# The third image channel is loaded through GpSimd's queue, the image rows are laid out anew, and the filter preparation moves behind the first images

### What is the reference?

```python
def tok(X, W, b, class_token, pos_embed):      # X: 64 images x 3 channels x 224 x 224, patches of 28 x 28
    patches = X.reshape(B, C, 8, 28, 8, 28).transpose(0, 2, 4, 1, 3, 5).reshape(B, 64, 2352)
    tokens = einsum('bpi,hi->bph', patches, W) + b          # hidden width 128
    return concatenate([cls, tokens], axis=1) * pos_embed   # 65 tokens per image
...
h = tok(x, ...)
h = h + attn(layernorm(h), W_proj, W_filt)     # three stages of causal convolution along the tokens, with gates
h = h + ffn(layernorm(h), switch_w, switch_b, expert_w, expert_b)   # 16 experts, top 1, with a capacity
```

### What does the change do?

- The image rows lie on 88 partitions instead of 84: the third channel on partitions 4 to 31, the first two alternating on 32 to 87, and partitions 0 to 3 are a gap that is set to zero once for each half of each slot (one by VectorE, three by GpSimd). The patch weights are ordered to match.
- SyncE issues the transfers of channels one and two (16 a group), GpSimd those of channel three (8 a group) and those of the expert weights.
- The raw projection and filter weights are prepared in the part of h that groups 2 to 7 write later, and no longer in the second slot; only the patch weights are left there. Group 1 is loaded when the patch weights are turned.
- The preparation of filters and projection on VectorE, ScalarE and TensorE comes behind the first units of images; the last patch weight columns are copied just before they are needed.
- The patch weights' transfer is issued ahead of the constants'.

```diff
 TOK = NP * NP
 SEQ = TOK + 1
 ROWS = C * PATCH
+LOW = P // 4 - PATCH
+TOP = P // 4 + 2 * PATCH
...
         x_raw = arena[:, 0:2 * XG].rearrange("p (s n) -> p s n", s=2)
-        a0 = XG
-        w_raw = arena[:, a0:a0 + ROWS * PATCH]; a0 += ROWS * PATCH
-        wp_raw = arena[:, a0:a0 + 4 * HID]; a0 += 4 * HID
-        wp_mid = arena[:, a0:a0 + 4 * HID]; a0 += 4 * HID
...
-        f_rows = arena[:, a0:a0 + ST * RHO].rearrange("p (i r) -> p i r", i=ST); a0 += ST * RHO
-        w_rows = arena[:, a0:a0 + ROWS * PATCH]; a0 += ROWS * PATCH
-        assert a0 <= 2 * XG
+        w_raw = arena[:, XG:XG + ROWS * PATCH]
+        w_rows = arena[:, XG + ROWS * PATCH:XG + (ROWS + TOP) * PATCH]
+
+        later = h[:, 2 * GT:NG * GT]
...
+        wp_raw = later[:, a0:a0 + 4 * HID]; a0 += 4 * HID
...
+        f_rows = later[:, a0:a0 + ST * RHO].rearrange("p (i r) -> p i r", i=ST); a0 += ST * RHO
+        assert a0 <= later.shape[1]
...
-        def load_images(eng, g, slot):
-
-            for i in range(GI):
-                for c in range(C):
-                    eng.dma_start(
-                        x_raw[c:ROWS:C, slot, i * XI:(i + 1) * XI].rearrange("p (h w) -> p h w", h=NP),
-                        x_src[g * GI + i, c]).then_inc(images_loaded[slot][2 * i // GI], 16)
-
-        X_LOADED = GI // 2 * C * 16
+        def load_images(eng, g, half, channels, loaded):
+
+            for i in range(half * GI // 2, (half + 1) * GI // 2):
+                to = x_raw[:, g % 2, i * XI:(i + 1) * XI].rearrange("p (h w) -> p h w", h=NP)
+                for c in channels:
+                    rows = to[LOW:P // 4] if c == C - 1 else to[P // 4 + c:TOP:2]
+                    eng.dma_start(rows, x_src[g * GI + i, c]).then_inc(loaded[g % 2][half], 16)
+
+        BY_SYNC, BY_GPSIMD = (0, 1), (2,)
+        X_LOADED = GI // 2 * 16
...
+        def zero_gap(eng, slot, half):
+
+            eng.memset(x_raw[0:LOW, slot, half * XG // 2:(half + 1) * XG // 2], 0.0).then_inc(gap_zeroed[slot][half], 1)
+
...
+        def wait_for_copies(eng, g):
+
+            copied = units_until(g) * NPC
+            eng.wait_ge(mains_ready, copied)
+            eng.wait_ge(extras_by_scalar, extras_before(copied, False))
+            eng.wait_ge(extras_by_vector, extras_before(copied, True))
...
         def wait_for_images(eng, g, t0, t1):
             for half in range(t0 // HT, t1 // HT):
-                eng.wait_ge(images_loaded[g % 2][half], (g // 2 + 1) * X_LOADED)
+                eng.wait_ge(images_loaded[g % 2][half], (g // 2 + 1) * X_LOADED * len(BY_SYNC))
+                eng.wait_ge(last_channel_loaded[g % 2][half], (g // 2 + 1) * X_LOADED * len(BY_GPSIMD))
+                if g < 2:
+                    eng.wait_ge(gap_zeroed[g][half], 1)
 
         def main_columns(g, t0, t1, p):
-            return x_chunk[0:ROWS, g % 2, t0:t1, p * PQ:(p + 1) * PQ]
+            return x_chunk[0:TOP, g % 2, t0:t1, p * PQ:(p + 1) * PQ]
...
         @block.sync
         def _(sp):
+            sp.dma_start(w_raw, tok_w).then_inc(patch_weights_loaded, 16)
             sp.dma_start(con[:], consts).then_inc(constants_loaded, 16)
-            sp.dma_start(w_raw, tok_w).then_inc(patch_weights_loaded, 16)
-            load_images(sp, 0, 0)
-
+            for half in range(2):
+                load_images(sp, 0, half, BY_SYNC, images_loaded)
+
+            sp.wait_ge(patch_weights_turned, NCK)
+            for half in range(2):
+                load_images(sp, 1, half, BY_SYNC, images_loaded)
             sp.wait_ge(prepared_by_scalar, A_F)
             sp.dma_start(toep_rows.rearrange("i a v r -> (a v) i r"), f_rows).then_inc(toeplitz_rows_stored, 16)
-            sp.wait_ge(prepared_by_vector, V_WPLO)
-
-            sp.wait_ge(prepared_by_tensor, T_F0)
-            sp.wait_ge(patch_weights_by_scalar, 3)
-            sp.wait_ge(patch_weights_by_vector, 3 + 2 * PQ)
+            for g in range(2, NG):
+                wait_for_copies(sp, g - 2)
+                for half in range(2):
+                    load_images(sp, g, half, BY_SYNC, images_loaded)
             sp.wait_ge(toeplitz_rows_stored, 16)
-            load_images(sp, 1, 1)
-            sp.dma_start(ew_raw.rearrange("p (e d) -> p e d", e=E), expert_w.rearrange("e f d -> f e d")).then_inc(expert_weights_loaded, 16)
-            sp.dma_start(sw_raw, switch_w).then_inc(expert_weights_loaded, 16)
-            sp.dma_start(stat[:, 64:64 + E], bass.AP(switch_b.tensor, offset=switch_b.offset, ap=[[0, P], [1, E]])
-                         ).then_inc(expert_weights_loaded, 16)
-            for g in range(2, NG):
-                copied = units_until(g - 2) * NPC
-                sp.wait_ge(mains_ready, copied)
-                sp.wait_ge(extras_by_scalar, extras_before(copied, False))
-                sp.wait_ge(extras_by_vector, extras_before(copied, True))
-                load_images(sp, g, g % 2)
             sp.dma_start(
...
             pool.memset(w_patch[HV:P], 0.0).then_inc(rings_zeroed, 1)
+            load_images(pool, 0, 0, BY_GPSIMD, last_channel_loaded)
+            load_images(pool, 0, 1, BY_GPSIMD, last_channel_loaded)
             for r in range(RING):
                 pool.memset(ring[HV:P, r], 0.0).then_inc(rings_zeroed, 1)
+            zero_gap(pool, 0, 1)
+            pool.wait_ge(patch_weights_turned, NCK)
+            for half in range(2):
+                load_images(pool, 1, half, BY_GPSIMD, last_channel_loaded)
+            for half in range(2):
+                zero_gap(pool, 1, half)
+
+            pool.dma_start(ew_raw.rearrange("p (e d) -> p e d", e=E), expert_w.rearrange("e f d -> f e d")).then_inc(expert_weights_loaded, 16)
+            pool.dma_start(sw_raw, switch_w).then_inc(expert_weights_loaded, 16)
+            pool.dma_start(stat[:, 64:64 + E], bass.AP(switch_b.tensor, offset=switch_b.offset, ap=[[0, P], [1, E]])
+                           ).then_inc(expert_weights_loaded, 16)
+            for g in range(2, NG):
+                wait_for_copies(pool, g - 2)
+                for half in range(2):
+                    load_images(pool, g, half, BY_GPSIMD, last_channel_loaded)
...
+                if m == 1:
+                    act.wait_ge(prepared_by_vector, V_MID)
+                    act.activation(w_hi[:, WP0:], wp_mid, ACT.Copy).then_inc(prepared_by_scalar, 1)
...
+            dve.memset(w_view[:, 0:LOW], 0.0).then_inc(patch_rows_ordered, 1)
+            zero_gap(dve, 0, 0)
             dve.wait_ge(patch_weights_loaded, 16)
-            dve.tensor_copy(w_rows.rearrange("p (r c j) -> p r c j", c=C, j=PATCH),
-                            w_raw.rearrange("p (c r j) -> p r c j", c=C, j=PATCH)).then_inc(patch_rows_ordered, 1)
+            dve.tensor_copy(w_view[:, LOW:P // 4], w_raw[:, (C - 1) * PATCH * PATCH:].rearrange("p (r j) -> p r j", j=PATCH)
+                            ).then_inc(patch_rows_ordered, 1)
+            dve.tensor_copy(w_view[:, P // 4:TOP].rearrange("p (r c) j -> p r c j", c=C - 1),
+                            w_raw[:, 0:(C - 1) * PATCH * PATCH].rearrange("p (c r j) -> p r c j", c=C - 1, j=PATCH)
+                            ).then_inc(patch_rows_ordered, 1)
...
+            last_columns(NCK - 2)
+
+            def prepare():
+                dve.wait_ge(small_loaded, 16 * N_SMALL)
+                dve.wait_ge(constants_loaded, 16)
...
+            def prepare_low():
+                dve.wait_ge(prepared_by_vector, V_MID)
+                dve.wait_ge(prepared_by_scalar, A_WPHI)
+                prep(dve.tensor_tensor(w_lo[:, WP0:], wp_mid, w_hi[:, WP0:].bitcast(F32), ALU.subtract))
...
+                    if n == FIRST:
+                        last_columns(NCK - 1)
...
-                        tokens(g - 1, (g - 1) % 2)
+                        tokens(g - 1, g % 2)
+                if m == 0:
+                    prepare()
+                if m == 2:
+                    prepare_low()
...
-            pe.wait_ge(patch_rows_ordered, 1)
+            pe.wait_ge(patch_rows_ordered, 3)
...
+            def class_filters():
+                pe.wait_ge(prepared_by_vector, V_FP0)
...
+                    if n == FIRST:
+                        pe.wait_ge(patch_weights_by_vector, 3 + 2 * PQ)
...
                 unit(m)
+                if m == 0:
+                    class_filters()
```

More of the change, by code:

```diff
@@ L146, in build @@
         x_raw = arena[:, 0:2 * XG].rearrange("p (s n) -> p s n", s=2)
-        a0 = XG
-        w_raw = arena[:, a0:a0 + ROWS * PATCH]; a0 += ROWS * PATCH
-        wp_raw = arena[:, a0:a0 + 4 * HID]; a0 += 4 * HID
-        wp_mid = arena[:, a0:a0 + 4 * HID]; a0 += 4 * HID
[L151 to L156, removed]
-        f_rows = arena[:, a0:a0 + ST * RHO].rearrange("p (i r) -> p i r", i=ST); a0 += ST * RHO
-        w_rows = arena[:, a0:a0 + ROWS * PATCH]; a0 += ROWS * PATCH
-        assert a0 <= 2 * XG
+        w_raw = arena[:, XG:XG + ROWS * PATCH]
+        w_rows = arena[:, XG + ROWS * PATCH:XG + (ROWS + TOP) * PATCH]
+        later = h[:, 2 * GT:NG * GT]
+        a0 = 0
```

(96 more changed lines are left out.)

### What did one profiled run look like?

The page is one execution under the profiler, slowest core; times in us unless marked ns, Lnnn a source line. Parts: engine busy times, 40 slices in busy tenths (PEclk is TensorE's granted clock), DMA queues, the critical chain, the costliest instruction groups (busy, mean ns, idle before and its releaser), DMA issues.

```text
span 501.6 us, 5449 instructions
## 1 busy us (share of the span) xinstructions
PE 395.4 (79%) x1673; PEld 268.0 (53%) x1673; DVE 363.1 (72%) x731; ACT 285.7 (57%) x501; POOL 137.4 (27%) x181
## 2 busy tenths in 40 slices
PE   2795295999789898968665498991798899888994
PEld 2574142444334446846333398991576577666753
DVE  2882574884959579669778522378999899999986
ACT  1494584985979699768988800031346352544321
POOL 6000000000000016021332000048454476656756
PEclk9799598899899999985777689997599899999998
DMA  7969999979998893380000019530000000000001
GB/s 248 229 172 222 238 224 233 227 208 228 222 221 230 221 235 157 120 128 0 1 1 0 1 23 145 99 71 4 1 0 2 21 2 21 22 22 21 2 22 45
DMA packets 78099, 53.79 MB, mean 107 GB/s; under 512 B 29254, under 2 KB 77078, under 8 KB 77846
## 3 DMA queue, kind: packets, MB, share of 16 engines
q1 hardware_dynamic: 77126, 52.92, 44.4%
q10 hardware_dynamic: 944, 0.53, 0.4%
HBM read 51.11 MB, written 5.47 MB: 113 GB/s over the span
## 4 chain that ended last, share of the span: by engine, by line
DVE 28%; SPq 25%; PE 18%; ACT 12%; issue 10%; DMA 4%; POOL 1%; DVEq 0%; POOLq 0%; ACTq 0%
SPq L261 23%; DVE arena L834 10%; PE ps L1583 6%; PE ps L1492 5%; ACT ring L1180 5%; ACT arena L1225 5%; DVE arena L1387 2%; DMA arena<-toeplitz_copies 2%; PE ps L1000 2%; SPq L284 2%; DMA toeplitz_rows<-arena 2%; PE ps L1002 1%; PE ps L1001 1%; DVE arena L796 1%; DVE arena L715 1%
## 5 line engine op out<-in xcount | busy, mean ns | idle before, releaser
L1492 PE MATMUL ps<-ring,w_patch 128*128 128x512 f32 (+1 forms) x420 | 155.6, 529 | 30.5 <-ACT ring L1180 28.7
L1180 ACT ACTIVATE ring<-arena 32x512 f32<-32x512 f32 (+1 forms) x150 | 146.8, 978 | 38.9 <-issue 34.1
L1492 PEld LDWEIGHTS ps<-ring,w_patch 128*128 128x128 f32 x420 | 81.5, 198 | 104.6 <-issue 80.6
L1332 DVE COPY ring<-arena 84x1536 f32<-84x1536 f32 (+1 forms) x70 | 89.0, 1352 | 51.5 <-DMA arena<-in_x_dram 46.2
L834 DVE COPY_PREDICATED arena<-arena,ps 128x512 f32<-128x512 int32 x99 | 72.1, 733 | 7.8 <-ACT arena L664 0.7
L1000 PE MATMUL ps<-w_hi,ring_hi 128*128 128x512 f32 x132 | 59.7, 452 | 7.3 <-DVE arena L834 7.3
L1112 POOL MEMSET arena<- 64x1024 f32 x8 | 9.7, 1252 | 178.1 <-ACT ring L1180 178.0
L664 ACT ACTIVATE arena<-ps,arena 128x128 f32<-128x128 f32 x132 | 37.5, 367 | 29.2 <-PE ps L1002 29.0
L1002 PE MATMUL ps<-w_hi,ring_lo 128*128 128x512 f32 x132 | 53.5, 405 | 0.0
L1001 PE MATMUL ps<-w_lo,ring_hi 128*128 128x512 f32 x132 | 53.3, 404 | 0.0
L1225 ACT ACTIVATE arena<-ps,stat 64x192 f32<-64x192 f32 x80 | 47.9, 599 | 7.9 <-DVE stat L1374 7.1
(11 more groups left out here) (168 smaller groups left out, 496.9 us busy)
## 6 DMA issues: line engine op xcount, KB each, us to landing
arena<-in_x_dram SPq DMA_DIRECT2D x192, 196.0 KB
arena<-toeplitz_copies SPq DMA_DIRECT2D x48, 128.0 KB, 3.8
toeplitz_copies<-toeplitz_rows SPq DMA_DIRECT2D x1, 3072.0 KB
out_dram<-h SPq DMA_DIRECT2D x14, 128.0 KB, 2.4
arena<-in_L_tok_W_dram SPq DMA_DIRECT2D x1, 1176.0 KB, 6.6
con<-in_constants_dram SPq DMA_DIRECT2D x1, 297.5 KB, 3.0
arena<-in_L_attn_W_proj_dram ACTq DMA_DIRECT2D x1, 256.0 KB, 6.8
arena<-in_L_attn_W_filt_dram ACTq DMA_DIRECT2D x1, 192.0 KB, 7.0
```

The lines of the kernel that those rows point to most:

```text
L1180: return act.activation(to, src, ACT.Copy)
L1332: dve.tensor_copy(ring_columns(n, t1 - t0), main_columns(g, t0, t1, p)).then_inc(mains_ready, 1)
L1492: ins = pe.matmul(ps[:, g % 2, t0:t1], w_patch[:, p, q], ring[:, n % RING, q, 0:t1 - t0], start=(p == 0 and q == 0), stop=(p == NPC - 1 an ...
```

### How long did it take before?

| | us |
|---|---|
| median of 3 runs | 502.07 (500.66 to 506.33) |
| the profiled execution | 503.41 |
| its span | 501.6 |
| PE busy | 395.4 (79%) |
| DVE busy | 363.1 (72%) |
| ACT busy | 285.7 (57%) |
| POOL busy | 137.4 (27%) |

### What did the forecast say?

Image loading was taken to set the pace up to 210 us, first through SyncE's issuing, then the transfer engines, with later work unchanged. 502 - 5 - 6 = 491 us, range 480 to 507.

### What happened to the run time?

Run time went up by 9.7%.

The changed kernel takes 552.05 us (551.72 to 552.86, 4 runs); the kernel before took 503.63 us (4 runs) beside it. The ratio is 1.0965, 95% interval 1.0893 to 1.1037: slower by 48 us, where 491 us was forecast. The profiled execution has a span of 550.5 us, against 501.6.

A forecast was written before the change was run, and what follows sets the result against it.

The forecast's parts named there:

- The hole in SyncE's queue goes, 5 us: Start: SyncE's pause from 22.99 to 30.77 us vanishes, so group 1 is complete near 51 us instead of 56.
- GpSimd is done in time at 1 us an issue: Before group 1's copies: 27 us of clearing plus 16 issues end at 43 us; at 2 us each, 59.
- With 16 of 24 transfers SyncE no longer limits, and the engines give 235 GB/s or more, 6 us: Image loading: SyncE needs about 14 us a group, engines 20.5, so 1 us less a group over six groups.
- The scaling of GB/s by the busy share: Image loading: 219 to 228 GB/s at 0.87 to 0.97 busy was scaled to 235 to 257 GB/s when full.
- The strongest way to the other side: GpSimd held up, 3 us a transfer: Image loading: GpSimd needs 24 us a group instead of 21.5, about 512 us; slower by over 1% had chance 0.20.
- both savings: The two forecast gains up to 210 us: 5 us at the start and 6 us over six groups.

The follow-up runs named there:

- rows mirrored: The changed kernel with the third channel, still issued by GpSimd, on partitions 60 to 87 and the first two alternating on 4 to 59: 530.72 us, ratio 1.0533.
- channels swapped: The changed kernel with GpSimd issuing the first channel and SyncE the second and third, nothing else changed: 511.07 us, ratio 1.0117.

### Why was the prediction wrong?

The kernel was forecast to fall from 502 to 491 us and rose to 552. **The main cause is that GpSimd's queue runs the next group's third channel ahead of the SyncE transfers that the present group still waits for, at the slow rate it has on 28 adjacent partitions.** The present group is then late and the next is complete only 13 us behind it, VectorE and ScalarE wait 20 to 25 us at every second group, and afterwards the transfer engines idle because both slots are full. Groups 1 to 6 took 40.8 us more (173.0 against 132.2). It was shown from both sides, by single edits of the changed kernel. Where GpSimd waited for SyncE's transfers of the group before to land, the kernel took 516.0 us, with the slow packets still there, and SyncE's part of group 2 had landed at 86.8 us instead of 101.2. Where GpSimd issued the first channel, on every other partition, it took 511.1 us, with nothing put in order; SyncE's part was through at 85.6 us. Each edit alone ends the stalls, so what they bring (36 and 41 us off the 552) is one loss and is not added. Neither half costs this alone: the new rows with all channels on SyncE took 497.9 us, and the old rows with the third channel on GpSimd 504.75 us, in a single run; there the next group's third channel ran ahead once, and group 1 started 5.9 us later. The rest of the 48 us is the start: group 1 was copied 7.4 us later than before.

Point by point:

- *The hole in SyncE's queue goes, 5 us.* The step is right and its size too: with all images issued by SyncE group 1 started at 51.8 us instead of 56.1, 4.3 us earlier, and the kernel was 1.2% faster (0.9877, 0.9808 to 0.9946). In the changed kernel the images of group 1 came in time too, with the last packet at 50.8 us, but nobody was free to take them until 63.6 us, 7.4 us later than before.
- *GpSimd is done in time at 1 us an issue.* It was: 0.62 us median, and its last clearing ended at 47.98 us. The step failed because it looked at when GpSimd is done, and not at what its clearings do to VectorE. VectorE's two weight-ordering copies took 4.9 and 6.9 us instead of 0.49 and 0.95 (with SyncE issuing all), so TensorE began to turn the weights at 20.8 us instead of 10.5 (9.7 before the change), and three ring copies of the first group took 7.4 us together instead of 1.2. With the gap clearings on ScalarE most of these copies were fast again and the kernel took 529.9 us, though group 1 still started at 63.0 us, as ScalarE was then busy with the clearing. The size of this cost is not a fixed sum: it shifts whether a stall falls on a group. Nor are the clearings enough for it: with SyncE issuing all images they stayed on GpSimd and held up ring copies as long (7.4 us), and group 1 started at 51.8 us.
- *With 16 of 24 transfers SyncE no longer limits, and the engines give 235 GB/s or more, 6 us.* This is the step that failed most, and it carries the main cause. It took the transfer engines for one pipe with one rate and one order, whoever fills it. From 60 to 200 us they gave 169 GB/s at a share of 0.79, against 220 at 0.87 before. Even where no stall remained, little was gained: with the first channel on GpSimd SyncE needed 124.7 us for 96 transfers, 1.3 us each, 216 GB/s came through, and groups 1 to 6 took 131.3 us instead of 132.2. With a single queue in the new rows they took 130.0. The scaling of GB/s by the busy share was not a forecast of what more issues would bring.
- *The strongest way to the other side: GpSimd held up, 3 us a transfer.* The direction was right, the mechanism was not. Eight issues took 4.9 us while VectorE was idle and 7 to 12 us beside its copies, well under the 24 us that this rival needed. Its 512 us also counts both savings, though a group of 24 us leaves no room for the second; by its own terms it is 502 + 15 + 5 - 5 = 517 us. The loss lay behind the issue, in the packets. By the Trainium skill, "SBUF — State Buffer", section "SBUF: two separate sides", a GpSimd transfer beside VectorE's copies waits for its descriptors; the slower issues agree with that, but it is not what cost the time.

### What carries over to other kernels?

A second queue takes away the order that one queue gave for free. Before giving part of a double-buffered load to another queue, ask whether its next batch can overtake the rest of this one, and if it can, make it wait for the batch before. Look at bytes per ns of engine time for each queue and destination, not at the busy share alone. And try the rest of a change without the second queue: here that was the fastest of all (497.9 us). Work that is moved to an idle GpSimd is not free either, when VectorE copies within SBUF at the same time.

### What did the runs show of the hardware that was not expected?

- GpSimd's queue joins five runs of 896 bytes into packets of 4480 bytes; SyncE's and ScalarE's queues send one run a packet. Mean packet times of GpSimd's queue, always with SyncE's queue in use: 278 ns to every other partition, 297 ns to every third, 356 and 400 ns to 28 adjacent ones (60 to 87, 4 to 31).
- What SyncE's queue moved by itself, with backlog, depended on where it wrote: 258 GB/s at a share of 0.83 on alternating partitions of 32 to 87 (changed kernel, 104 to 113 us), but 179 GB/s at 1.00 on alternating partitions of 4 to 59 (rows mirrored, 104 to 115 us). It was 220 GB/s at 0.99 with the second and third channel (channels swapped, 96 to 105 us), and 225 with all three channels in the new rows, as in the old ones (219 to 228). Why is left open.
- A GpSimd memset and a VectorE copy within SBUF exclude each other: the copy of 784 columns that started at 8.96 us ended at 13.85, just behind the ring clearings (13.42), and the next one, of 1568 columns, at 20.69, just behind the gap clearing (19.85). The Trainium skill, "SBUF — State Buffer", section "SBUF: two separate sides", calls the shared port pair an exclusive lock for a whole instruction, and the trace agrees; here one copy stayed out through four memsets in a row. It goes the other way too: with SyncE issuing all, the gap clearing that met the two copies took 7.53 us and the next one 6.06, while the copies kept their 0.49 and 0.95 us.
- The gap clearings touch only 4 partitions and cost as much a column as the ring clearings on 64: 6.1 to 6.4 us for 7168 columns, against 5.35 us for 6144. One took 8.1 us beside VectorE's copies.
